# A four-layer RWKV stage on one core: norms moved from ScalarE to VectorE, transposes regrouped by channel block, mixes and weight conversion moved

### Which function is being tuned?

```
x = layernorm(x, ln0_w, ln0_b)
for l in range(4):
    h = layernorm(x, ln1_w[l], ln1_b[l]); hh = time_shift(h)
    xk, xv, xr = (h * m + hh * (1 - m) for m in (tmk[l], tmv[l], tmr[l]))
    k, v = xk @ Wk[l].T, xv @ Wv[l].T          # 256 x 256
    sr = sigmoid(xr @ Wr[l].T)
    x = x + (sr * wkv(time_decay[l], time_first[l], k, v)) @ Wo[l].T   # wkv: a scan over the tokens
    h = layernorm(x, ln2_w[l], ln2_b[l]); hh = time_shift(h)
    xk, xr = (h * m + hh * (1 - m) for m in (cmk[l], cmr[l]))
    kf = square(relu(xk @ Wck[l].T))           # 256 -> 1024
    kv = kf @ Wcv[l].T                         # 1024 -> 256
    x = x + sigmoid(xr @ Wcr[l].T) * kv
```

### Which lines change?

- Both norms' normalised tiles are made on VectorE, `(x - mean) * rs` in one tensor_scalar a tile, so GpSimd no longer makes `-mean * rs`. The second norm stands after the exponents, the first one inside the scan.
- The transposes are grouped by channel block: four tiles of one block fill a PSUM bank of 512 columns, and the 64-token tile goes, for both blocks, to unused columns of a bank of `ps_mat`. ScalarE evicts four pieces (512, 64, 512, 64 columns) where it evicted six.
- The value and gate mixes of chunk s+2 stand at the end of VectorE's step s, and no longer between the residual tiles of step s+1.
- The channel-key weight of the next layer is converted in the step that follows the last channel keys of a layer, between the evictions of channel values. ScalarE evicts four key and value blocks in a row before the exponentials.

```diff
--- before.py
+++ after.py
...
     PASSES = ((0, 0), (0, 1), (1, 0))
+    MAIN = 4 * P
+    REST = CT - MAIN
     taken = []
...
 
-        t1_ready = made("t1_ready", len(GROUPS))
-        t2_ready = made("t2_ready", len(GROUPS))
+        t1_ready = made("t1_ready", NB + 1)
...
         cv_ready = made("cv_ready", NT)
 
-        t1_out = made("t1_out", 2 * len(GROUPS))
-        t2_out = made("t2_out", 2 * len(GROUPS))
...
-        rs1_made = made("rs1_made", 2)
-        rs2_made = made("rs2_made", 2)
+        ve1 = made("ve1", 1)
+        ve2 = made("ve2", 1)
+        rs1_made = made("rs1_made", 1)
+        rs2_made = made("rs2_made", 1)
 
         def credit(eng, *sems):
...
                     sp.sem_clear(x)
+                for q in range(2, PIECES):
+                    load_piece(0, q)
                 with nc.sync.Fori(0, LAYERS - 1) as l:
-                    for q in range(2, PIECES):
-                        load_piece(l, q)
                     for q in range(2):
                         load_piece(l + 1, q)
-
                     sp.wait_ge(a_ready.sem, a_ready.at((l, 3)))
                     sp.sem_inc(carrier, 1)
                     load(Wa.rearrange("p s b n -> p (s b n)"), "Wkvr", l + 1, wa_in)
                     sp.wait_ge(wo_ready.sem, wo_ready.at((l, 3)))
                     load(flat(Wo), "Wo", l + 1, wo_in)
+                    for q in range(2, PIECES):
+                        load_piece(l + 1, q)
                     sp.wait_ge(cr_ready.sem, cr_ready.at((l, 3)))
                     load(flat(Wcr), "Wcr", l + 1, wcr_in)
                     sp.wait_ge(cv_ready.sem, cv_ready.at((l, 3)))
                     load(flat(Wcv), "Wcv", l + 1, wcv_in)
-                for q in range(2, PIECES):
-                    load_piece(LAYERS - 1, q)
 
             @block.gpsimd
...
                 credit(pool, ve1, ve2, rs1_made, rs2_made, sigmoid, gated, res2)
 
-                def root(mv, vr_, rs_, nb_, stats, ve, done, step):
+                def root(mv, vr_, rs_, stats, ve, done, step):
                     pool.wait_ge(stats.sem, stats.at(step))
                     pool.sem_inc(carrier, 1)
                     nc.gpsimd.tensor_scalar(vr_, mv[:, :, 1], 1.0, EPS, ALU.mult, ALU.add).then_inc(ve.sem, 1)
-                    nc.gpsimd.tensor_scalar(nb_, mv[:, :, 0], -1.0, 0.0, ALU.mult, ALU.add).then_inc(ve.sem, 1)
                     pool.wait_ge(ve.sem, ve.at(step, 1))
                     nc.gpsimd.tensor_tensor(rs_, vr_, half_neg[:, 0:NT], ALU.pow).then_inc(done.sem, 1)
-                    pool.wait_ge(done.sem, done.at(step, 1))
-                    pool.wait_ge(ve.sem, ve.at(step))
-                    nc.gpsimd.tensor_tensor(nb_, nb_, rs_, ALU.mult).then_inc(done.sem, 1)
-
-                norm1 = lambda s: root(mv1, vr[:, 0, :], rs1[:], nb1[:], mv1_made, ve1, rs1_made, s)
-                norm2 = lambda s: root(mv2, vr[:, 1, :], rs2[:], nb2[:], mv2_made, ve2, rs2_made, s)
+
+                def norm1(s):
+                    root(mv1, vr[:, 0, :], rs1[:], mv1_made, ve1, rs1_made, s)
+
+                def norm2(s):
+                    root(mv2, vr[:, 1, :], rs2[:], mv2_made, ve2, rs2_made, s)
 
                 def step(s):
-                    channel = later(s, -1) if has(s, -1) else None
-                    if channel:
-                        low_pieces(channel, range(2))
                     norm2(s)
-                    if channel:
-                        low_pieces(channel, range(2, PIECES))
                     if has(s, 2):
                         norm1(later(s, 2))
-                    if channel:
-                        residual2(channel)
-
-                def low_pieces(s, qs):
-
-                    if s[1] == 0:
-                        for q in qs:
-                            pool.wait_ge(wck_high, s[0] * PIECES + (q + 1))
-                            of = slice(q * PIECE, (q + 1) * PIECE)
-                            nc.gpsimd.tensor_tensor(Wcks[:, 1, of], Wck[:, q % 2], Wcks[:, 0, of], ALU.subtract
-                                                    ).then_inc(wck_low, 1)
+                    if has(s, -1):
+                        residual2(later(s, -1))
+
+                def low_pieces(layer, qs):
+
+                    for q in qs:
+                        pool.wait_ge(wck_high, layer * PIECES + (q + 1))
+                        of = slice(q * PIECE, (q + 1) * PIECE)
+                        nc.gpsimd.tensor_tensor(Wcks[:, 1, of], Wck[:, q % 2], Wcks[:, 0, of], ALU.subtract
+                                                ).then_inc(wck_low, 1)
 
                 def residual2(s):
...
                                                 ).then_inc(sigmoid.sem, 1)
+                    if s[1] == CHUNKS - 1 and has(s, 1):
+                        low_pieces(s[0] + 1, range(PIECES))
                     for q, tiles in enumerate(GROUPS):
                         r = TILES[tiles[0]][1]
...
-                def transposes(xn, made_, ready, bank, free, s):
-
-                    for q, tiles in enumerate(GROUPS):
-                        wait(made_, s, tiles[-1] + 1)
-                        free(q)
-                        if TILES[tiles[0]][1] < P:
-                            pe.sem_inc(carrier, 1)
-                        dst = ps_t[:, bank(q), :]
-                        width = sum(TILES[i][1] for i in tiles)
-                        for i in tiles:
-                            r = TILES[i][1]
-                            at = TILES[i][0] - TILES[tiles[0]][0]
-                            for b in range(NB):
-                                a = nc.tensor.transpose(dst[:, b * width + at:b * width + at + r],
-                                                        xn[0:r, i, b * P:(b + 1) * P], ident[0:r, 0:r])
+                def transposes(xn, made_, ready, rest, free, keys_evicted, s):
+
+                    for b in range(NB):
+                        free(b)
+                        for i in range(NT - 1):
+                            if b == 0:
+                                wait(made_, s, i + 1)
+                            a = nc.tensor.transpose(ps_t[:, b, i * P:(i + 1) * P], xn[:, i, b * P:(b + 1) * P], ident[:])
                         a.then_inc(ready.sem, 1)
-
-                def t1(s, first=False):
-                    def free(q):
-                        if first:
-                            if s[1] == 1 or q == 2:
-                                wait(t1_out, (0, s[1] - 1) if q < 2 else s, 6 if q < 2 else 2)
-                        elif q < 2:
-                            wait(t2_out, later(s, -2), 2 * q + 4)
+                    keys_evicted()
+                    wait(made_, s)
+                    pe.sem_inc(carrier, 1)
+                    for b in range(NB):
+                        a = nc.tensor.transpose(ps_mat[:, rest, HALF + b * REST:HALF + (b + 1) * REST],
+                                                xn[0:REST, NT - 1, b * P:(b + 1) * P], ident[0:REST, 0:REST])
+                    a.then_inc(ready.sem, 1)
+
+                def t1(s, keys_evicted, first=False):
+                    def free(b):
+                        if not first:
+                            wait(t2_out, later(s, -2), 2 * b + 1)
+                        elif s[1] == 1:
+                            wait(t1_out, (0, 0))
+                    transposes(xn1, xn1_made, t1_ready, 2, free, keys_evicted, s)
+
+                def t2(s, keys_evicted):
+                    def free(b):
+                        if has(s, 1):
+                            wait(t1_out, later(s, 1), 2 * b + 1)
                         else:
-                            wait(t1_out, s, 2)
-                    transposes(xn1, xn1_made, t1_ready, lambda q: (q + 1) % 2, free, s)
-
-                def t2(s):
-                    def free(q):
-                        if q == 2:
-                            wait(t2_out, s, 2)
-                        elif has(s, 1):
-                            wait(t1_out, later(s, 1), 2 * q + 4)
-                        else:
-                            wait(t2_out, later(s, -1), 6 - 2 * q)
-                    transposes(xn2, xn2_made, t2_ready, lambda q: q % 2, free, s)
+                            wait(t2_out, later(s, -1), 2 * b + 1)
+                    transposes(xn2, xn2_made, t2_ready, 0, free, keys_evicted, s)
 
                 def channel_major(dst_pair, w, x):
...
                     if channel:
                         channel_values(channel, range(1))
                     if has(s, 2):
-                        t1(later(s, 2))
+                        t1(later(s, 2), evicted)
                     if channel:
                         channel_values(channel, range(1, NT))
 
-                t1((0, 0), True)
+                t1((0, 0), lambda: None, True)
                 weights(wa_in, (0, 0))
                 keys((0, 0), range(6), None)
...
-                    for q, tiles in enumerate(GROUPS):
```

(149 more changed lines are left out.)

### What did one profiled run look like?

The page is one execution under the profiler, slowest core; times in us unless marked ns, Lnnn a source line. Parts: engine busy times, 40 slices in busy tenths (PEclk is TensorE's granted clock), DMA queues, the critical chain, the costliest instruction groups (busy, mean ns, idle before and its releaser), DMA issues. The chain is left out here.

```text
span 1822.1 us, 26549 instructions
## 1 busy us (share of the span) xinstructions
PE 1440.3 (79%) x9168; PEld 1113.2 (61%) x9168; DVE 1250.4 (69%) x2344; ACT 771.9 (42%) x1513; POOL 598.2 (33%) x678
## 2 busy tenths in 40 slices
PE   6613579898889998989989987787777864699993
PEld 5512457776677766776767766455555543577773
DVE  3768998879778987789778822556666554556563
ACT  0012364566445664566545543122222221465652
POOL 1840133232422234223333123333535441223233
PEclk9856799999999999999999999798888895799997
DMA  5410000000100001000010000300000001453444
GB/s 188 156 65 0 1 24 18 7 1 7 48 1 23 2 7 48 1 18 7 1 41 1 1 1 24 129 1 1 19 9 18 9 27 66 157 146 88 138 90 117
DMA packets 36015, 77.54 MB, mean 43 GB/s; under 512 B 6648, under 2 KB 24504, under 8 KB 32184
## 3 DMA queue, kind: packets, MB, share of 16 engines
q1 hardware_dynamic: 28856, 66.51, 10.4%
q0 software_dynamic: 7040, 9.52, 3.0%
HBM read 56.40 MB, written 19.61 MB: 42 GB/s over the span
## 5 line engine op out<-in xcount | busy, mean ns | idle before, releaser
L758 PE MATMUL rw_ps_tok<-rw_Wcv,rw_kf 128*128 128x256 f32 (+1 forms) x1536 | 260.7, 348 | 0.0
L737 PE MATMUL rw_ps_mat<-rw_xa,rw_Wa 128*128 128x288 f32 x768 | 216.3, 444 | 38.9 <-ACT rw_V L915 33.7
L758 PEld LDWEIGHTS rw_ps_tok<-rw_Wcv,rw_kf 128*128 128x128 f32 (+1 forms) x1536 | 221.0, 173 | 32.9 <-issue 5.5
L737 PEld LDWEIGHTS rw_ps_mat<-rw_xa,rw_Wa 128*128 128x128 f32 x768 | 157.1, 208 | 93.7 <-ACT rw_V L915 32.9
L785 PE MATMUL rw_ps_mat<-rw_xk,rw_Wcks 128*128 128x288 f16 x1536 | 194.6, 289 | 8.0 <-DVE rw_xk L1141 4.4
L785 PEld LDWEIGHTS rw_ps_mat<-rw_xk,rw_Wcks 128*128 128x128 f16 x1536 | 151.1, 99 | 51.1 <-DVE rw_xk L1141 5.0
L675 POOL TENSOR_TENSOR rw_kv<-rw_tr,rw_kv 128x512 f32<-128x512 f32 (+1 forms) x48 | 59.0, 1229 | 232.3 <-ACT rw_kv L958 232.3
L2195 POOL DMA_INDIRECT total<-ep_y,ep_row_i x40 | 68.0, 1700 | 174.9 <-DVE ep_y L2345 169.1
L758 PE MATMUL rw_ps_tok<-rw_Wo,rw_ys 128*128 128x256 f32 (+1 forms) x384 | 81.1, 380 | 55.5 <-DVE rw_ys L1192 37.0
L958 ACT ACTIVATE rw_kv<-rw_ps_tok 128x256 f32<-128x256 f32 (+1 forms) x96 | 33.3, 347 | 209.9 <-PE rw_ps_tok L758 209.7
L1084 DVE SCALAR_TENSOR_TENSOR X<-rw_ps_tok,X 128x256 f32<-128x256 f32 (+1 forms) x96 | 34.7, 371 | 126.3 <-PE rw_ps_tok L758 125.9
(11 more groups left out here) (226 smaller groups left out, 2961.7 us busy)
## 6 DMA issues: line engine op xcount, KB each, us to landing
ep_W<-in_W SPq DMA_DIRECT2D x16, 1024.0 KB, 6.8
tok_pT<-in_patchesT SPq DMA_DIRECT2D x4, 1728.0 KB, 12.0
tok_pR<-in_patches SPq DMA_DIRECT2D x4, 1536.0 KB, 15.4
exp_in<-at_zeros SPq DMA_DIRECT2D x4, 1170.0 KB, 8.0
ep_xr<-exp_in SPq DMA_DIRECT2D x8, 520.0 KB, 4.3
rw_Wck<-in_Wck SPq DMA_DIRECT2D x16, 256.0 KB, 2.6
rw_Wcv<-in_Wcv SPq DMA_DIRECT2D x4, 1024.0 KB, 5.0
rw_Wa<-in_Wkvr SPq DMA_DIRECT2D x4, 768.0 KB, 4.2
```

Of the source, the lines that this page charges most:

```text
L737: a = nc.tensor.matmul(ps_mat[:, 2 * dst_pair + h, 0:HALF], w(b), x(b)[:, h * HALF:(h + 1) * HALF], start=(b == 0), stop=(b == NB - 1))
L758: a = nc.tensor.matmul(ps_tok[rows, bank, 0:of.stop - of.start], x[:, m, first:first + r], w[:, m, of], start=(m == 0), stop=(m == depth - 1))
```

### How fast was the old version?

| what | value |
|---|---|
| median of 3 runs | 1820.03 us (1816.84 to 1823.26) |
| profiled execution | 1824.1 us, its span 1822.1 us |
| PE busy | 1440.3 us (79%) |
| DVE busy | 1250.4 us (69%) |
| ACT busy | 771.9 us (42%) |
| POOL busy | 598.2 us (33%) |
| granted clock, mean | 0.903 |
| DMA | 77.54 MB, mean 43 GB/s |

### What was predicted before the run?

TensorE was taken to bound the kernel before, VectorE's 53.8 us cycle after. Steps fall from about 58 to 54 us: 58 us over 14 to 15 steps, less about 3 in first chunks; 1765 us expected, between 1742 and 1798.

### What happened to the run time?

Slower: a run takes 1.9% more time than it did.

| | median | runs |
|---|---|---|
| before | 1821.64 us | 1816.84 to 1826.07 |
| changed | 1854.33 us | 1852.15 to 1858.45 |

The ratio is 1.0187, 95% interval 1.016 to 1.0214: 33 us slower, where 55 us faster had been forecast (1765 from 1820).

What follows compares the result with a forecast made beforehand.

Steps and rivals of the forecast that it cites:

- TensorE's side: Three TensorE waits removed or shortened: 82 us in 850, or 5.5 in a step.
- TensorE's wait for the eviction of V: Last key products wait for ScalarE's eviction, behind the second norm's five activations; 31.4 us in 850 to be removed.
- its wait for a third transpose group: TensorE waits until the third transpose group's bank is evicted; 23.5 and 14.4 us in 850 to be removed.
- its wait for the residual: Output product's wait for a residual, to be partly removed since no mix stands before one; 12.6 us in 850.
- VectorE's sum: VectorE's cycle in a step: 48.8 + 3.5 + 1.5 = 53.8 us, now the longer one.
- The norms, 3.5 us: Ten tensor_scalars a step added on VectorE, at 0.35 us each, 3.5 us together.
- The tokenizer's price of 0.56 us an operation: Time of the tokenizer's two-scalar tensor_scalar beside a busy GpSimd; at that price the norms add 5.6 us a step.
- The 48.8 us taken over as a constant: VectorE's busy time in a 57.5 us step before the change, used as the base of its new cycle.
- The idle time in the residual, 1.5 us: VectorE's residual is paced by TensorE without work to fill it, about 1.5 us idle a step.
- The start: First chunks, where VectorE's chain is the path: about 3 us less gain.
- a floor of 52.5 for TensorE: TensorE's shortest step once the waits are removed, about 52.5 us.
- The slower case: Tensor_scalars at 0.56 us, VectorE idle 4 us in the residual: cycle 58.4 us, about 1830 us; slower given 0.07.

### Why was the prediction wrong?

**The main cause.** The two norms on VectorE fill the idle time that had kept VectorE and GpSimd apart. With the norms alone put back on ScalarE the kernel took 1788.5 us, 66 us less than the changed kernel (1854.3) and 32 less than before. Over twelve whole steps (a step is one chunk in one layer, 16 in all) VectorE was busy for 48.7 us a step before and for 56.7 in the changed kernel: 3.4 us more for the norms, and 4.7 because its time-shift differences and copies, its mixes and a few short operations take longer when they run beside GpSimd's second residual. With that residual cut to 8 of 256 columns VectorE was busy for 52.0 us a step, so that the 4.7 us were gone, and the changed kernel took 1773.5 us, 81 less; the same cut in the kernel before saved 11 us. The 66 and the 81 us overlap and don't add up: either change breaks the chain that makes the loss.

**TensorE's side was right in two of three waits.** The forecast removed TensorE's wait for the eviction of V and its wait for a third transpose group, and shortened its wait for the residual (VectorE's addition of the output product to X, which frees the PSUM bank that the next output tile needs): 82 us in 850. The first two are gone from the trace. The third, 12.6 us before, grew to 91.2, because VectorE now comes late to the residual.

**VectorE's sum was where it failed.** The forecast step was 48.8 us busy + 3.5 for the norms + 1.5 idle = 53.8 us. The mean of twelve steps of the changed kernel was 60.93 us: 48.67 + 3.37 for the norms + 4.66 of longer operations + 4.23 idle. Term by term:

- *The norms, 3.5 us: right.* Their two sets of five operations took 1.69 and 1.67 us. The tokenizer's price of 0.56 us an operation, taken for the way to a slower kernel, did not come.
- *The 48.8 us taken over as a constant: wrong, by 4.7 us.* This is the step that failed, and the largest error of the sum. It took the durations of a kernel in which VectorE waited 8.57 us for the output product while GpSimd ran its second residual, and kept them for one without that wait. A difference of 128x1150 went from 1.38 to 1.97 us on average, and a copy of 32 columns from 0.23 to 0.92. The sum had no term for GpSimd, whose multiply and add stood at exactly that time before.
- *The idle time in the residual, 1.5 us: undersized; it was 3.5,* and with the short waits elsewhere 4.2 a step. While VectorE finishes its mixes TensorE stands still for 6 to 7 us, its granted clock is then 0.50 (1.2 GHz), and the last three output tiles come 1.8, 1.3 and 0.6 us after VectorE is ready for them. Twelve extra matmuls in that gap kept the clock at 1.00, cut VectorE's wait for those tiles from 46.1 to 25.6 us in 800, and the kernel from 1854.3 to 1842.7 us.

The start was undersized too. The forecast took off 3 us for the first chunks, where VectorE's chain is the path; in the profiled executions the third of the 16 scans was through 10 us later than before. The twelve steps behind it add 27 us, and what follows the last scan is 9 us shorter, for a reason that stays open; together that is the 28 us between the two profiled executions.

The sum also treated VectorE as the longer chain by just 1.3 us, 53.8 against a floor of 52.5 for TensorE. That floor lay under TensorE's own busy time, 53.2 us a step before and 53.4 in the changed kernel, and the shortest mean step of any kernel run, the changed one with GpSimd's residual cut, was 55.0 us. So a forecast so near to a change of the bounding engine rested on terms of which two were guesses. The slower case was priced at 1830 us with 0.07; its condition of 4 us idle nearly held, its dear norms did not, and the collisions stood in neither case.

**The move of the mixes was not the fault by itself.** Alone, in the kernel before, it gained 15 us: 1804.5 us, since the output tiles and residuals then follow each other 0.86 us apart and VectorE has 5.6 us of slack left. In the changed kernel, with the norms on VectorE, it cost 41 us: with the mixes put back the kernel took 1813.8 us, the time of before. A part that pays with slack costs without it.

**What is shown and what is not.** That GpSimd's residual lengthens VectorE's operations and that this is on the path only after the change is shown by the two cuts. How the engines block each other is seen only in the trace: a 32-column copy of VectorE starts at 537.97 us and ends at 539.11, GpSimd's add ends at 539.05. The Trainium skill, SBUF — State Buffer, section "Who interferes with whom", says that VectorE and GpSimd share one pair of ports: a VectorE operation with two SBUF inputs contends with a GpSimd operation that reads SBUF, a copy in a two-port mode contends too, and the one that comes second blocks. The trace agrees (1.15 us for a copy that takes 0.20). The same section leaves an operation with at most one SBUF input, outside the two-port modes, untouched. The trace agrees there too: the reciprocal takes 7.34 us in both kernels, with about 1.6 us of GpSimd's work beside it in both. The transposes and the weight conversion were not run alone; the kernel with the norms back and the kernel before with the mixes moved alone differ in them, and there they are worth 16 us (1804.5 to 1788.5).

### What carries over to other kernels?

Before work goes to an engine with slack, look at what other engines do during its idle time: on VectorE that slack may be what keeps its operations clear of GpSimd's, and the durations read from the profile hold only while it is there. Where the sum brings two engines within a few per cent of each other, price the chain for the new bounding engine from its own rows, with its waits for the partner at the clock that the partner will have after standing idle. Of a change made of parts, time the part that loads the new bounding engine by itself: here all but the norms was a gain of 32 us.

### What did the runs show of the hardware?

- An operation of VectorE on 128x256 with two per-partition scalars took 0.40 us, and on 128x16 still 0.28: shortening it to 1/16 took away a third. To price such an operation it has to be left out, not shortened.
- GpSimd loses too. Of its two tensor_scalars on 128x512 in a step, 0.63 us each before, the first took 3.0 to 3.6 us in the changed kernel, where it falls beside VectorE's two-input operations on 1152 columns, which kept their 1.34 us; the second, beside the one-input reciprocal, kept its 0.62. Each engine was the one to wait in one part of the same step.
- After 6.70 us without a matmul the granted clock was 0.50 for the next 4.8 us; with matmuls that nobody needed in the gap it was 1.00.
